# Recommendation tower on one core: each sample's pairwise products moved to one of four column tiles of TensorE, eight groups to a PSUM bank

## The chip, the cores and the metric

One core of a Trainium2 chip runs the whole program. The metric is device time in microseconds (us). The kernel before was run three times; a further run was profiled.

## The reference

For each of 2048 samples, 26 rows of 128 numbers are taken from 26 tables and stand beside a dense row. All pairwise dot products of these 27 rows and the dense row itself go through a small network of three layers.

```python
e = jnp.stack([tbl_0[ids[:, 0]], ..., tbl_25[ids[:, 25]]], axis=1)
sd = jnp.einsum('bfd,bd->bf', sparse_values, dense_features)
ss = jnp.einsum('bfd,bgd->bfg', sparse_values, sparse_values)
pairs = ss[:, iu, ju]                     # above the diagonal
z = jnp.concatenate([dense_features, sd, pairs], axis=1)
h = jnp.concatenate([z, r_dense_features], axis=1)
h = jnp.maximum(h @ W_top1 + b_top1, 0.0)
h = jnp.maximum(h @ W_top2 + b_top2, 0.0)
y = h @ W_top3
```

## The kernel before

The batch is worked in 8 halves of 256 samples (`k` is the half), and each half in two turns `t` of 128 samples. The program of each engine is written out by hand, half after half; what ties the engines together are semaphores.

- **Rows by gather.** Eighteen tables come by indirect DMA, issued by GpSimd (POOL, L359): 18 for each turn, 288 in all, into `emb`. TensorE transposes them in five pieces (`turn`, L408, into `turn_ps`), and ScalarE (ACT) or VectorE (DVE) copies them into `embT`, where 128 partitions hold the 128 numbers of a row and the columns run over turn, group of four samples (32 groups to a turn), sample and row (32 columns to a sample, of which 27 are used).
- **Rows by one-hot.** Eight small tables lie in SBUF. DVE writes one-hot matrices (`onehot`, L804, 64 instructions to a half), TensorE multiplies them with the tables (`hot`, `look_up`, L389), ACT copies the result into `embT`. There are three one-hot buffers, so 24 of the 64 instructions of a half can be written ahead, in the half before; the other 40 wait for a buffer.
- **Products.** `gram(k, t)` (L428) makes all products of a turn. One matmul takes a group of four samples: its weights are 122 columns of `embT` (four samples, 32 columns apart), and what streams past them are the 4 x 26 columns of the same four samples. Of the four by four blocks only the four on the diagonal are wanted. Four groups fill a PSUM bank, and four banks (`hot_ps` and `dots_ps`, two each, together `DOTS_PS`) are used in turn, so a `gram` fills eight.
- **Copying out.** `dots_out` on DVE copies samples 0 and 1 of each bank (one instruction to a sample, 32 x 104), `dots_out` on ACT samples 2 and 3. Between the banks stand small pieces of other work: splits of the pair features (`pair_lo`, `pair_hi`), and one-hot instructions written ahead (`ahead`). GB is the number of banks in a `gram`, 8 before.
- **Network.** The products of a half are written to memory (`spill`) and read back sorted by pair; in the half after, `layer1`, and one later `layer2` and `layer3` (L471, L524 in `final`), are laid between the transposes.

The order on TensorE in a half from the third on is: eight `hot`, `turn(k, 0)` with layer 2, `gram(k, 0)`, layer 3, `turn(k, 1)` with layer 1, `gram(k, 1)`. In the last half layer 1 comes whole before `turn(7, 1)`, and after `gram(7, 1)` the last samples go straight through the network (`END_...`).

Of the kernel before, what the change touches and what calls it, by code (L numbers as in the profile page):

```python
# [24 lines left out]
BATCH, TABLES, D = 2048, 26, 128  # L25
HALF, TILE, SPG = 256, 128, 4
JT = TILE // SPG
# [3 lines left out]
COLS = TABLES  # L31
# [21 lines left out]
NG, NH = len(GATHERED), len(HOT)  # L53
TGROUPS = [list(range(a, min(a + 4, NG))) for a in range(0, NG, 4)]
GR = len(TGROUPS)
GB = JT // 4
UNITS = 3
HB = (NH + 1) // 2

# [54 lines left out]
def build(nc, ids_tiles, ids_hot, dense_t, tables, w1_dense, w1_pairs, b1, w2, b2, w3, spill, y):  # L114
# [4 lines left out]
    with ctx:  # L119
        def sb(name, shape, dt=fp32):  # L120
            return ctx.enter_context(nc.sbuf_tensor(name, shape, dt))
# [7 lines left out]
        dense = sb("dense", [D, HALF])  # L129
        dense_hi, dense_lo = sb("dense_hi", [D, HALF], f32r), sb("dense_lo", [D, HALF], f32r)  # L130
        emb = sb("emb", [128, 2, NG * D])
        embT = sb("embT", [D, 2, JT, SPG, ROWS])
        onehot = sb("onehot", [128, UNITS, HOT_CH, HALF], f32r)
        hot_hi = sb("hot_hi", [HOT_K, NH, HOT_CH * D], f32r)
        hot_lo = sb("hot_lo", [HOT_K, NH, HOT_CH * D], f32r)
# [70 lines left out]

            return embT[:, slot, :, :, first:first + count]

        def dots_part(t, b, s):

            at = t * JT + 4 * b
            return dots[32 * s:min(32 * s + 32, PACKED), :, at:at + 4]

        def dots_bank(b, s):
            v = DOTS_PS[b % 4][32 * s:min(32 * s + 32, PACKED), :].rearrange("p (g c) -> p c g", g=4)
            return v[:, s * 32:s * 32 + COLS, :]

        jobs = [(n % RAW, HOT_K, HOT_CH * D, hot_hi[:, n, :], hot_lo[:, n, :]) for n in range(NH)]
        jobs.append((2, 128, M1 * H2, w2_hi[:, :], w2_lo[:, :]))
# [151 lines left out]
        def _(pe):  # L371
# [40 lines left out]
            def gram(k, t):  # L412

                done = turned_before(GR * (t + 1))
                if t == 1:
                    pe.wait_ge(turned_v, TURNS.count("v") * k + done[0])
                pe.wait_ge(turned_a, TURNS.count("a") * k + done[1])
                pe.wait_ge(dense_in, k + 1)
                pe.wait_ge(hot_in, HB * (k + 1) + 2)
                for b in range(GB):  # L420
                    u = t * GB + b
                    if u >= 4 or k:
                        pe.wait_ge(dots_v, 2 * GB * k + u - 3)
                        pe.wait_ge(dots_a, 2 * GB * k + u - 3)
                    for m in range(4):
                        group = embT[:, t, 4 * b + m, :, :]
                        out = DOTS_PS[b % 4][0:PACKED, m * 128:(m + 1) * 128].rearrange("p (s c) -> p s c", s=SPG)
                        mm = nc.tensor.matmul(out[:, :, 0:COLS], group.rearrange("d s r -> d (s r)")[:, 1:PACKED + 1],  # L428
                                              group[:, :, 0:COLS], start=True, stop=True)
                    mm.then_inc(dots_full, 1)  # L430

            def misc_bank(q, i):
# [211 lines left out]
        def _(act):  # L644
            def copy(out, in_):
                return nc.scalar.activation(out, in_, ACT.Copy)  # L646

            def split(j):
                data = staged(act, j)
                copy(jobs[j][3], data).then_inc(split_hi, 1)  # L650
# [14 lines left out]
            def dots_out(k, t, between={}):  # L665
                if k and t == 0:
                    act.wait_ge(s_spill, 16 * SPG * k)
                for b in range(GB):
                    if b in between:
                        between[b]()  # L670
                    act.wait_ge(dots_full, 2 * GB * k + t * GB + b + 1)
                    for s in (2, 3):
                        out = copy(dots_part(t, b, s), dots_bank(b, s))
                    out.then_inc(dots_a, 1)

            def pair_hi(q, i):
                act.wait_ge(s_fetch, 16 * FETCHES * (q + 1))
# [16 lines left out]
            def layer2_out(q):  # L694
                misc_wait(act, q, LAYER2)
                for m in range(M2):
                    out = nc.scalar.activation(h2[:, m, :], misc_ps[LAYER2 % 2][:, m * HALF:(m + 1) * HALF],
                                               ACT.Relu, bias=b2s[:, m:m + 1])
                out.then_inc(misc_a, 1)

            def dense_hi_out(k):
                act.wait_ge(s_dense, 16 * (k + 1))
                copy(dense_hi[:, :], dense[:, :]).then_inc(dense_split_hi, 1)

            def first_half():
# [12 lines left out]
                hot_out(0, 3)  # L718
                act.wait_ge(split_lo, TJ)
                dots_out(0, 0, {3: lambda: split(TJ + 2), 4: lambda: dense_hi_out(0)})  # L720
                turn_out(0, 1, 0, GR)
                split(FOLD)
                dots_out(0, 1)

            def half(k):
                q, p, last = k - 1, k - 2, k == NHALF - 1
                if p >= 0:
                    layer1_hi(p, 0)
                    layer1_hi(p, 1)
                for b in range(HB):  # L730
                    hot_out(k, b)
                turn_out(k, 0, 0, GR)
                dots_out(k, 0, {0: lambda: p < 0 or layer2_out(p), 2: lambda: pair_hi(q, 0), 4: lambda: pair_hi(q, 1)})
                if last:
                    for i in range(2):
                        layer1_out(q, i)
                        layer1_hi(q, i)
                    dense_hi_out(k)
                    turn_out(k, 1, 0, GR)
                    dots_out(k, 1, {1: lambda: layer2_out(q)})  # L740
                else:
                    turn_out(k, 1, 0, 4)
                    layer1_out(q, 0)
                    turn_out(k, 1, 4, GR)
                    dots_out(k, 1, {1: lambda: layer1_out(q, 1), 3: lambda: dense_hi_out(k)})

            for j in range(4):
                split(j)
# [28 lines left out]
        def _(dve):  # L777
            def copy(out, in_):
                return nc.vector.tensor_copy(out, in_)  # L779
# [40 lines left out]
            def dots_out(k, t, between={}, ahead={}):  # L820
                if k and t == 0:
                    dve.wait_ge(s_spill, 16 * SPG * k)
                for b in range(GB):
                    if b in between:
                        between[b]()
                    dve.wait_ge(dots_full, 2 * GB * k + t * GB + b + 1)
                    for s in (0, 1):
                        out = copy(dots_part(t, b, s), dots_bank(b, s))
                    out.then_inc(dots_v, 1)
                    if b in ahead:  # L830
                        one_hot_ahead(*ahead[b])

# [23 lines left out]
            def first_half():  # L856
                dense_rows(0)
                for n in range(UNITS, NH):
                    one_hot_again(0, n)
                    split(n)  # L860
                split(TJ)
                dve.wait_ge(s_ids, 16)
                stage_next(0, 0)
                dve.wait_ge(s_cast[0], 32)
                dve.wait_ge(hot_done, NH)
                split(TJ + 1)
                dots_out(0, 0, {3: lambda: split(TJ + 2)}, {b: (b - 4, 1) for b in range(4, GB)})
                dve.wait_ge(s_raw[jobs[FOLD][0]], landed(jobs[FOLD][0], FOLD))
                v = raw[jobs[FOLD][0]]
                nc.vector.tensor_tensor(v[:, 0:H1], v[:, 0:H1], v[:, H1:2 * H1], ALU.add).then_inc(s_fold, 1)  # L870
                one_hot_ahead(4, 12)
                for g in range(GR):
                    if TURNS[GR + g] == "v":
                        turn_copy(dve, copy, 0, 1, g)
                        if g == 1:
                            dense_lo_out(0)
                stage_next(0, 1)
                split(FOLD)
                dve.wait_ge(split_lo, NJ)
                nc.vector.memset(feats[:, 2, :], 0.0).then_inc(feats_clear, 1)  # L880
                dots_out(0, 1, {}, {b: (16 + b, 1) for b in range(GB)})

            def half(k):
                q, p, last = k - 1, k - 2, k == NHALF - 1
# [10 lines left out]
                if not last:  # L895
# [2 lines left out]
                    one_hot_ahead(0, 8)  # L898
                    stage_next(k, 0)
                    one_hot_ahead(8, 4)  # L900
                dots_out(k, 0, {3: lambda: pair_lo(q, 0), 5: lambda: pair_lo(q, 1)},
                         {} if last else {b: (12 + i, 1) for i, b in enumerate((0, 1, 6, 7))})
                if p >= 0:
                    result(p)
                if last:
# [7 lines left out]
                            one_hot_ahead(*((16, 4) if g == 1 else (20, 4)))  # L913
                if not last:
                    stage_next(k, 1)
                dots_out(k, 1, {} if last else {4: lambda: dense_lo_out(k)})
                if last:
                    result(q)

            nc.vector.memset(rows(0, SLOTS, ROWS - SLOTS), 0.0).then_inc(hot_in, 1)  # L920
            nc.vector.memset(rows(1, SLOTS, ROWS - SLOTS), 0.0).then_inc(hot_in, 1)
            nc.vector.memset(ids_sb[:, 2 * NHALF:, :], 0)
# [99 lines left out]
```

## Time and profile before

| | |
|---|---|
| three runs | median 403.58 us, 403.39 to 403.71 |
| the profiled execution | 402.44 us, of which the span from the first to the last instruction is 400.5 us |
| matmul busy | 360.1 us, 90% of the span |
| DVE, ACT, POOL busy | 283.0, 183.0, 278.1 us |
| mean granted TensorE clock | 0.981 |

A busy share says that an engine had instructions under way, not that the end waits for it; matmul rows overlap, and what one matmul costs is the distance from its start to the next one's.

### The profile page before, as it was taken

Reading aid. Unit: us, or ns where it says so; the run is one execution under the profiler, and the core shown is the slowest. Engines: PE = TensorE matmul, PEld = TensorE weight load, DVE = VectorE, ACT = ScalarE, POOL = GpSimd, SP = SyncE. Lnnn points to the kernel's source line nnn. Section 1 sums busy time; section 2 is a strip of 40 time slices with the busy share of each in tenths; the row PEclk is TensorE's granted clock in tenths of the full one; section 3 lists DMA queues with packets and bytes.
Section 4 is the critical chain, followed back from the end, with each engine's and each line's share of the span. In section 5 each row is a group of like instructions: output and inputs, shape, how many; then the busy total and the mean of one; then the engine's idle time right before and its main releaser. Section 6 shows DMA issues by size and latency. Waiting matters only on the chain.

```text
span 400.5 us, 8371 instructions
## 1 busy us (share of the span) xinstructions
PE 360.1 (90%) x3001; PEld 350.2 (87%) x3001; DVE 283.0 (71%) x909; ACT 183.0 (46%) x494; POOL 278.1 (69%) x295
## 2 busy tenths in 40 slices
PE   0766849989999999999999999999999999999897
PEld 0755839969998999899998999899998999899797
DVE  5997487979588757958588757959497857914343
ACT  2345524145542736245532736155523745164542
POOL 6777777777777777777777777777777777775000
PEclk9999687999999999999999999999999999999999
DMA  7995511642354133431353134331354135331000
GB/s 193 264 242 180 182 54 53 177 120 87 93 140 142 58 89 106 121 123 52 106 145 133 55 93 120 101 123 55 105 139 137 56 94 134 89 122 47 13 2 1
DMA packets 39654, 43.53 MB, mean 109 GB/s; under 512 B 26709, under 2 KB 31086, under 8 KB 39615
## 3 DMA queue, kind: packets, MB, share of 16 engines
q1 hardware_dynamic: 30399, 24.12, 21.0%
q0 software_dynamic: 9216, 18.89, 16.8%
q8 instruction: 24, 0.39, 0.4%
q14 instruction: 15, 0.12, 0.1%
HBM read 38.13 MB, written 4.85 MB: 107 GB/s over the span
## 4 chain that ended last, share of the span: by engine, by line
PE 59%; DVE 31%; ACT 4%; DMA 3%; issue 2%; SPq 1%; DVEq 0%
DVE onehot L804 26%; PE misc_ps L471 15%; PE hot_ps L428 14%; PE dots_ps L428 14%; PE turn_ps L408 7%; PE hot_ps L389 4%; DMA h<-tbl 3%; DVE h_lo L783 2%; PE misc_ps L524 2%; ACT h_hi L646 1%; DVE hot_lo L783 1%; ACT embT L646 1%; DMA pairs_all<-w_pairs 1%; ACT dots L646 1%; PE hot_ps L471 1%
## 5 line engine op out<-in xcount | busy, mean ns | idle before, releaser
L359 POOL DMA_INDIRECT emb<-tbl,index x288 | 277.3, 963 | 89.3 <-issue 86.6
L804 DVE TENSOR_SCALAR onehot<-ids_cast,row_id 125x256 fp32r<-125x256 int32 x512 | 161.7, 383 | 16.9 <-PE hot_ps L389 12.5
L389 PE MATMUL hot_ps<-onehot,hot_hi 125*128 125x256 f32 x512 | 129.2, 292 | 23.3 <-DVE hot_lo L783 16.9
L389 PE MATMUL hot_ps<-onehot,hot_lo 125*128 125x256 f32 x512 | 125.4, 284 | 0.0
L389 PEld LDWEIGHTS hot_ps<-onehot,hot_hi 125*128 125x128 f32 x512 | 98.7, 193 | 29.1 <-issue 18.8
L389 PEld LDWEIGHTS hot_ps<-onehot,hot_lo 125*128 125x128 f32 x512 | 98.9, 193 | 0.0
L646 ACT ACTIVATE embT<-hot_ps 128x256 f32<-128x256 f32 x64 | 28.1, 520 | 89.5 <-PE hot_ps L389 89.5
L428 PE MATMUL hot_ps<-embT 128*122 128x104 f32 x512 | 63.2, 278 | 4.3 <-ACT embT L646 3.6
L428 PEld LDWEIGHTS hot_ps<-embT 128*122 128x122 f32 x512 | 60.5, 196 | 5.2 <-issue 3.6
L779 DVE COPY dots<-hot_ps 32x104 f32<-32x104 f32 x128 | 32.8, 256 | 43.1 <-PE hot_ps L428 41.5
L428 PE MATMUL dots_ps<-embT 128*122 128x104 f32 x512 | 61.2, 273 | 0.0
L428 PEld LDWEIGHTS dots_ps<-embT 128*122 128x122 f32 x512 | 58.8, 191 | 0.0
L646 ACT ACTIVATE embT<-turn_ps 128x512 f32<-128x512 f32 (+1 forms) x64 | 39.4, 652 | 28.4 <-PE turn_ps L408 28.2
L408 PE MATMUL turn_ps<-ident,emb 128*128 128x128 f32 x288 | 40.8, 277 | 8.3 <-DVE embT L779 4.9
L646 ACT ACTIVATE dots<-hot_ps 32x104 f32<-32x104 f32 (+1 forms) x128 | 31.8, 249 | 33.1 <-PE hot_ps L428 31.7
L408 PEld LDWEIGHTS turn_ps<-ident,emb 128*128 128x128 f32 x288 | 32.9, 144 | 10.8 <-issue 10.7
L779 DVE COPY dots<-dots_ps 32x104 f32<-32x104 f32 x128 | 32.8, 256 | 12.6 <-PE dots_ps L428 11.0
L646 ACT ACTIVATE dots<-dots_ps 32x104 f32<-32x104 f32 (+1 forms) x128 | 31.8, 249 | 14.6 <-PE dots_ps L428 13.1
L471 PE MATMUL misc_ps<-pairs_lo,w1p_hi 128*128 128x256 f32 (+1 forms) x84 | 23.7, 282 | 0.0
L471 PE MATMUL misc_ps<-pairs_hi,w1p_hi 128*128 128x256 f32 (+1 forms) x84 | 23.7, 282 | 0.0
L471 PE MATMUL misc_ps<-pairs_hi,w1p_lo 128*128 128x256 f32 (+1 forms) x84 | 23.5, 280 | 0.0
L783 DVE TENSOR_TENSOR h_lo<-h,h_hi 128x256 fp32r<-128x256 f32 x32 | 12.3, 420 | 11.1 <-ACT h_hi L646 11.0
(111 smaller groups left out, 328.2 us busy)
## 6 DMA issues: line engine op xcount, KB each, us to landing
ids_cast<-ids_hot SPq DMA_DIRECT2D x9, 640.0 KB, 4.4
spill<-dots SPq DMA_DIRECT2D x28, 169.0 KB
emb<-tbl,index POOLq DMA_INDIRECT x288, 2.5
ids_cast<-ids_hot SPq DMA_DIRECT2D x8, 384.0 KB, 3.7
dots<-tbl SPq DMA_DIRECT2D x3, 448.0 KB
pairs_all<-tbl SPq DMA_DIRECT2D x3, 448.0 KB
dense<-dense_t SPq DMA_DIRECT2D x9, 128.0 KB
h<-tbl SPq DMA_DIRECT2D x2, 448.0 KB
```

Of the source, the lines that this page charges most:

```text
L359: pool.indirect_dma_start(emb[:, t, n * D:(n + 1) * D], None, tables[table], bass.IndirectOffsetOnAxis(index[:, t, table:table + 1], 0)).t ...
L389: mm = nc.tensor.matmul(out, part[:, c * D:(c + 1) * D], onehot[0:HOT_K, unit, c, :], start=(c == 0 and part is high), stop=(c == HOT_CH - ...
L408: mm = nc.tensor.transpose(turn_ps[u % 2][:, m * 128:(m + 1) * 128], emb[:, t, n * D:(n + 1) * D], ident[:, :])
L428: mm = nc.tensor.matmul(out[:, :, 0:COLS], group.rearrange("d s r -> d (s r)")[:, 1:PACKED + 1], group[:, :, 0:COLS], start=True, stop=True)
L471: mm = nc.tensor.matmul(out, w, x, start=start and n == 0, stop=stop and n == len(terms) - 1)
L524: mm = nc.tensor.matmul(ps[:, a:a + 1], h2[:, c, a * 128:(a + 1) * 128], w3s[:, c:c + 1], start=(c == 0), stop=(c == M2 - 1))
L646: return nc.scalar.activation(out, in_, ACT.Copy)
L779: return nc.vector.tensor_copy(out, in_)
L783: return nc.vector.tensor_tensor(out, full, high, ALU.subtract)
L804: out = nc.vector.tensor_scalar(onehot[0:HOT_K, n % UNITS, c, :], ids, row_id[0:HOT_K, c:c + 1], None, ALU.is_equal)
```

## The change

Each sample gets a matmul of its own: 32 weight columns, 26 streamed columns, written to 32 PSUM partitions by one of the four column tiles (`tile_position=(0, 32 * s)`). The products of a group then lie under each other in 32 columns instead of side by side in 128, so that a bank takes eight groups in half its width, a `gram` fills four banks, and one copy of 64 partitions by 208 numbers on each of DVE and ACT empties a bank. The tables that lay other work between the banks are rewritten for four banks; they hold the same work. `embT` gets one column more, zeroed, because the weights of a sample start one column on.

```diff
+GPB = 8
+GB = JT // GPB
-        embT = sb("embT", [D, 2, JT, SPG, ROWS])
+        embT_all = sb("embT_all", [D, 2 * JT * SPG * ROWS + 1])
+        embT = embT_all[:, 0:2 * JT * SPG * ROWS].rearrange("d (t j s r) -> d t j s r", t=2, j=JT, s=SPG)
...
-        def dots_bank(b, s):
-            v = DOTS_PS[b % 4][32 * s:min(32 * s + 32, PACKED), :].rearrange("p (g c) -> p c g", g=4)
-            return v[:, s * 32:s * 32 + COLS, :]
+        def dots_bank(b, side):
+            v = DOTS_PS[b % 4][64 * side:64 * side + 64, 0:GPB * 32].rearrange("p (g c) -> p c g", g=GPB)
+            return v[:, 0:COLS, :]
...
-                    for m in range(4):
-                        group = embT[:, t, 4 * b + m, :, :]
-                        out = DOTS_PS[b % 4][0:PACKED, m * 128:(m + 1) * 128].rearrange("p (s c) -> p s c", s=SPG)
-                        mm = nc.tensor.matmul(out[:, :, 0:COLS], group.rearrange("d s r -> d (s r)")[:, 1:PACKED + 1],
-                                              group[:, :, 0:COLS], start=True, stop=True)
+                    for m in range(GPB):
+                        for s in range(SPG):
+                            one = ((t * JT + GPB * b + m) * SPG + s) * ROWS
+                            mm = nc.tensor.matmul(DOTS_PS[b % 4][32 * s:32 * s + 32, m * 32:m * 32 + COLS],
+                                                  embT_all[:, one + 1:one + 1 + ROWS], embT_all[:, one:one + COLS],
+                                                  start=True, stop=True, tile_position=(0, 32 * s))
                     mm.then_inc(dots_full, 1)
...
-                    for s in (2, 3):
-                        out = copy(dots_part(t, b, s), dots_bank(b, s))
-                    out.then_inc(dots_a, 1)
+                    copy(dots_part(t, b, 1), dots_bank(b, 1)).then_inc(dots_a, 1)
...
-                dots_out(k, 0, {3: lambda: pair_lo(q, 0), 5: lambda: pair_lo(q, 1)},
-                         {} if last else {b: (12 + i, 1) for i, b in enumerate((0, 1, 6, 7))})
+                dots_out(k, 0, {2: lambda: pair_lo(q, 0), 3: lambda: pair_lo(q, 1)},
+                         {} if last else {b: (12 + b, 1) for b in range(GB)})
```

On TensorE, `gram(2, 0)` stands so in the program before, behind the last two transposes of `turn(2, 0)` (a row with "x3" stands for three instructions; the name in front of the arrow is the bank):

```order
L408 MATMUL turn_ps<-ident,emb 128x128
L428 MATMUL hot_ps<-embT 122x4x26 [waits dots_v,hot_in,dots_a,dense_in,turned_a]
L428 MATMUL hot_ps<-embT 122x4x26 x3
L428 MATMUL hot_ps<-embT 122x4x26 [waits dots_a,dots_v]
L428 MATMUL hot_ps<-embT 122x4x26 x3
L428 MATMUL dots_ps<-embT 122x4x26 [waits dots_a,dots_v]
L428 MATMUL dots_ps<-embT 122x4x26 x3
L428 MATMUL dots_ps<-embT 122x4x26 [waits dots_a,dots_v]
L428 MATMUL dots_ps<-embT 122x4x26 x3
```

These are its first four banks of eight. The same place of the changed program:

```order
L410 MATMUL turn_ps<-ident,emb 128x128
L430 MATMUL hot_ps<-embT_all 32x26 [waits hot_in,dots_v,dense_in,dots_a,turned_a,turned_v]
L430 MATMUL hot_ps<-embT_all 32x26 x31
L430 MATMUL hot_ps<-embT_all 32x26 [waits dots_a,dots_v]
L430 MATMUL hot_ps<-embT_all 32x26 x31
L430 MATMUL dots_ps<-embT_all 32x26 [waits dots_a,dots_v]
L430 MATMUL dots_ps<-embT_all 32x26 x31
L430 MATMUL dots_ps<-embT_all 32x26 [waits dots_a,dots_v]
L430 MATMUL dots_ps<-embT_all 32x26 x31
```

That is the whole `gram`: 128 small matmuls in four banks of 32, where 32 large ones stood in eight banks of four.

On DVE, `dots_out` of a `gram(k, 0)` in the steady part, with the one-hots and the splits between its copies, stands so before:

```order
L779 COPY dots<-hot_ps 32x26x4 x2
L804 TENSOR_SCALAR onehot<-ids_cast,row_id 125x256
L779 COPY dots<-hot_ps 32x26x4 x2
L804 TENSOR_SCALAR onehot<-ids_cast,row_id 125x256
L779 COPY dots<-dots_ps 32x26x4 x2
L783 TENSOR_TENSOR pairs_lo<-pairs_all,pairs_hi 128x512
L779 COPY dots<-dots_ps 32x26x4 x2
L779 COPY dots<-hot_ps 32x26x4 x2
L783 TENSOR_TENSOR pairs_lo<-pairs_all,pairs_hi 105x256
L779 COPY dots<-hot_ps 32x26x4 x2
L779 COPY dots<-dots_ps 32x26x4 x2
```

And so in the changed program:

```order
L780 COPY dots<-hot_ps 64x26x8
L805 TENSOR_SCALAR onehot<-ids_cast,row_id 125x256
L780 COPY dots<-hot_ps 64x26x8
L805 TENSOR_SCALAR onehot<-ids_cast,row_id 125x256
L784 TENSOR_TENSOR pairs_lo<-pairs_all,pairs_hi 128x512
L780 COPY dots<-dots_ps 64x26x8
L805 TENSOR_SCALAR onehot<-ids_cast,row_id 125x256
L784 TENSOR_TENSOR pairs_lo<-pairs_all,pairs_hi 105x256
L780 COPY dots<-dots_ps 64x26x8
L805 TENSOR_SCALAR onehot<-ids_cast,row_id 125x256
```

Sixteen copies have become four; the two splits and the four one-hots are the same, in other gaps.

## Rows read from the trace of the kernel before

**Rows 1.** The page's busy times and the clock over 40 slices of the span

```profile
PE 360.1 (90%) x3001; PEld 350.2 (87%) x3001; DVE 283.0 (71%) x909; ACT 183.0 (46%) x494; POOL 278.1 (69%) x295
...
PEclk9999687999999999999999999999999999999999
```

**Rows 2.** Chain that ended last: start us, us, what; one steady half

```profile
223.13 1.69 PE hot_ps L428 x16
...
229.94 0.81 PE misc_ps L524 x8
...
243.59 1.72 PE dots_ps L428 x16
246.60 0.83 DVE h_lo L783 x2
...
250.39 9.95 DVE onehot L804 x32
260.38 2.18 PE hot_ps L389 x16
```

**Rows 3.** Weight loads in order of time: start us, us from first start to last end

```profile
41.74 3.38 PEld L428 LDWEIGHTS hot_ps<-embT 128*122 128x122 f32 x16 [3.26 <-issue]
...
193.63 1.80 PEld L428 LDWEIGHTS hot_ps<-embT 128*122 128x122 f32 x16
195.35 1.79 PEld L428 LDWEIGHTS dots_ps<-embT 128*122 128x122 f32 x16
...
397.45 0.97 PEld L524 LDWEIGHTS misc_ps<-w3s,h 128*128 128x128 f32 x8 [0.79 <-DVE h L945]
```

**Rows 4.** Groups by line and form: busy us, mean ns of one, idle before

```profile
L428 PE MATMUL hot_ps<-embT 128*122 128x104 f32 x512 | 63.2, 278 | 4.3 <-ACT embT L646 3.6 <-DVE embT L779 0.5 <-issue 0.2
L428 PE MATMUL dots_ps<-embT 128*122 128x104 f32 x512 | 61.2, 273 | 0.0
```

**Rows 5.** Line 465's and line 524's own answers: ns shortest/median/longest of one

```profile
L465 PEld LDWEIGHTS misc_ps<-ident,pairs_all x4: 112/112/112, 388.9 to 389.2; 128*64 128x64 f32 x4
L524 PEld LDWEIGHTS misc_ps<-w3s,h x64: 186/192/192, 140.6 to 398.2; 128*128 128x128 f32 x64
L428 PEld LDWEIGHTS dots_ps<-embT x512: 187/187/330, 45.0 to 383.8; 128*122 128x122 f32 x171
```

**Rows 6.** Weight loads right behind a wait, in order of time

```profile
32.30 0.42 PEld L408 LDWEIGHTS turn_ps<-ident,emb 128*128 128x128 f32 x4 [1.31 <-issue]
```

**Rows 7.** Groups by line and form: the copies on DVE and ACT

```profile
L779 DVE COPY dots<-dots_ps 32x104 f32<-32x104 f32 x128 | 32.8, 256 | 12.6 <-PE dots_ps L428 11.0
...
L646 ACT ACTIVATE dots<-dots_ps 32x104 f32<-32x104 f32 x64 | 15.9, 248 | 13.9 <-PE dots_ps L428 13.1
...
L779 DVE COPY embT<-turn_ps 128x512 f32<-128x512 f32 x16 | 11.6, 726 | 5.9 <-PE turn_ps L408 5.7
...
L646 ACT ACTIVATE embT<-turn_ps 128x256 f32<-128x256 f32 x16 | 6.4, 401 | 6.8 <-PE turn_ps L408 6.7
```

**Rows 8.** ACT in order of time behind the end of a gram

```profile
156.26 0.51 ACT L646 ACTIVATE dots<-dots_ps 32x104 f32<-32x104 f32 x2 [0.34 <-PE dots_ps L428]
156.80 1.15 ACT L646 ACTIVATE h_hi<-h 128x512 fp32r<-128x512 f32 x2
```

**Rows 9.** POOL in order of time: the first, two near 322, and the last gather

```profile
3.36 1.10 POOL L359 DMA_INDIRECT emb<-tbl,index  x1 [1.78 <-DMA index<-ids_tiles]
...
322.04 0.94 POOL L359 DMA_INDIRECT emb<-tbl,index  x1 [0.30 <-issue]
...
367.21 0.94 POOL L359 DMA_INDIRECT emb<-tbl,index  x1 [0.30 <-issue]
```

**Rows 10.** The page's DMA issues: the gathers, median us to landing

```profile
emb<-tbl,index POOLq DMA_INDIRECT x288, 2.5
```

**Rows 11.** PE in order of time: the last transposes of turn (6, 1)

```profile
324.47 0.44 PE L408 MATMUL turn_ps<-ident,emb 128*128 128x128 f32 x2
```

**Rows 12.** Chain that ended last: the last transposes of turn (7, 1)

```profile
376.34 0.22 PE turn_ps L408 x2
```

More of the change, by code:

```diff
@@ L55 @@
 GR = len(TGROUPS)
-GB = JT // 4
+GPB = 8
+GB = JT // GPB
 UNITS = 3
@@ L207, in rows, with dots_part @@
             return embT[:, slot, :, :, first:first + count]
-        def dots_part(t, b, s):
-            at = t * JT + 4 * b
-            return dots[32 * s:min(32 * s + 32, PACKED), :, at:at + 4]
-        def dots_bank(b, s):
-            v = DOTS_PS[b % 4][32 * s:min(32 * s + 32, PACKED), :].rearrange("p (g c) -> p c g", g=4)
-            return v[:, s * 32:s * 32 + COLS, :]
+        def dots_part(t, b, side):
+            at = t * JT + GPB * b
+            return dots[64 * side:64 * side + 64, :, at:at + GPB]
+        def dots_bank(b, side):
+            v = DOTS_PS[b % 4][64 * side:64 * side + 64, 0:GPB * 32].rearrange("p (g c) -> p c g", g=GPB)
+            return v[:, 0:COLS, :]
         jobs = [(n % RAW, HOT_K, HOT_CH * D, hot_hi[:, n, :], hot_lo[:, n, :]) for n in range(NH)]
@@ L719, in first_half @@
                 act.wait_ge(split_lo, TJ)
-                dots_out(0, 0, {3: lambda: split(TJ + 2), 4: lambda: dense_hi_out(0)})
+                dots_out(0, 0, {1: lambda: split(TJ + 2), 2: lambda: dense_hi_out(0)})
                 turn_out(0, 1, 0, GR)
@@ L732, in half @@
                 turn_out(k, 0, 0, GR)
-                dots_out(k, 0, {0: lambda: p < 0 or layer2_out(p), 2: lambda: pair_hi(q, 0), 4: lambda: pair_hi(q, 1)})
+                dots_out(k, 0, {0: lambda: p < 0 or layer2_out(p), 1: lambda: pair_hi(q, 0), 2: lambda: pair_hi(q, 1)})
                 if last:
@@ L744, in half @@
                     turn_out(k, 1, 4, GR)
-                    dots_out(k, 1, {1: lambda: layer1_out(q, 1), 3: lambda: dense_hi_out(k)})
+                    dots_out(k, 1, {1: lambda: layer1_out(q, 1), 2: lambda: dense_hi_out(k)})
             for j in range(4):
@@ L826, in dots_out @@
                     dve.wait_ge(dots_full, 2 * GB * k + t * GB + b + 1)
-                    for s in (0, 1):
-                        out = copy(dots_part(t, b, s), dots_bank(b, s))
-                    out.then_inc(dots_v, 1)
+                    copy(dots_part(t, b, 0), dots_bank(b, 0)).then_inc(dots_v, 1)
                     if b in ahead:
@@ L866, in first_half @@
                 split(TJ + 1)
-                dots_out(0, 0, {3: lambda: split(TJ + 2)}, {b: (b - 4, 1) for b in range(4, GB)})
+                dots_out(0, 0, {1: lambda: split(TJ + 2)}, {2: (0, 2), 3: (2, 2)})
                 dve.wait_ge(s_raw[jobs[FOLD][0]], landed(jobs[FOLD][0], FOLD))
@@ L880, in first_half @@
                 nc.vector.memset(feats[:, 2, :], 0.0).then_inc(feats_clear, 1)
-                dots_out(0, 1, {}, {b: (16 + b, 1) for b in range(GB)})
+                dots_out(0, 1, {}, {b: (16 + 2 * b, 2) for b in range(GB)})
             def half(k):
@@ L915, in half @@
                     stage_next(k, 1)
-                dots_out(k, 1, {} if last else {4: lambda: dense_lo_out(k)})
+                dots_out(k, 1, {} if last else {3: lambda: dense_lo_out(k)})
                 if last:
                     result(q)
+            nc.vector.memset(embT_all[:, 2 * JT * SPG * ROWS:], 0.0)
             nc.vector.memset(rows(0, SLOTS, ROWS - SLOTS), 0.0).then_inc(hot_in, 1)
```

## The prediction, made before the changed kernel ran

> **What bounds the kernel now.** I read the page first: matmuls are under way for 90% of the span, and the granted clock is at full speed in all but a few early slices [rows 1]. A busy share does not say that the end waits for TensorE, so I went to the chain that ended last. A steady half shows there as TensorE from the first product of a `gram` to the last (223.13 to 229.94 and again up to 245.3), then a stretch in which ACT and DVE hold it up (the split of the hidden layer and 40 one-hots, 245.3 to 260.38), then TensorE again [rows 2]. So the products lie on the chain all the way, 6.81 us for one `gram`, and 16 of them make 109 us; DVE is on the chain only behind a `gram`, never inside one.
>
> Inside a `gram` the time is set by weight loads. A group of four samples gives two matmul records (1024 for 512 groups) [rows 4], each with its own weight load. Sixteen weight loads of 122 columns start 1.72 us apart (193.63 to 195.35), 0.107 us each [rows 3]. Layer 3 shows that what streams past does not matter: its weights are 128 columns, it streams one column where the products stream 104, and its eight loads take (0.97 - 0.19) / 7 = 0.111 us each [rows 3, 5]. A load itself lasts 187 ns with 122 columns and 192 with 128, 0.83 ns for a column [rows 5]; take that from 0.107 us and 5 to 6 ns are left that do not depend on columns. At the half clock of the early slices the first `gram` pays (3.38 - 0.33) / 15 = 0.203 us a load [rows 1, 3, 5], so what I see is array time, not the rate at which instructions are issued.
>
> There is a second bound, and it is close. POOL issues 288 gathers without a break, 3.36 to 368.15 [rows 9]; a gather lands 2.5 us after its issue [rows 10]. The gather issued at 322.04 lands at 324.5, and the last transposes of turn (6, 1) start at 324.47 [rows 9, 11]: by then TensorE has used up all the lead that the gathers had. The last gather lands at 369.7, its transposes stand at 376.34 [rows 9, 12]. Nothing that TensorE saves before 324.5 can reach the end, and after it at most 6.6 us can until the last transposes.
>
> **The change, part by part.**
>
> *The products.* A `gram` had 32 x 2 = 64 records; it will have 128 x 2 = 256, if an fp32 matmul still makes two. Each loads 32 columns and streams 26. By the law of the rows, 0.83 x 32 + 5.5 = 32 ns a record: 256 x 32 = 8.2 us for a `gram`, against 6.8. The columns loaded hardly change (4 x 32 for 122); the fixed part is paid four times as often. So +1.4 us for each of 16, **+22 us**.
>
> The trace has no matmul on a column tile and no weight load this small, so both ends have to be bounded. From above: records come no faster than they do now, 0.107 us, since no row shows a steady distance below that; then a `gram` is 27.4 us and the kernel 329 us slower. The row that speaks against such a floor is the one behind a wait: four loads of transposes in 0.42 us with 140 ns for the last leave 0.28 us for three distances, and as two of them are the ordinary 0.11 the first is about 0.06 [rows 6]. So a load and its matmul can be issued within 0.06 us, which is a nearer upper end: 256 x 0.056 = 14.3 us, +120 us in all. From below: the loads of four tiles run beside each other, and only something like a fourth of the column time is left, 8 to 10 ns a record, 2.5 us a `gram`. Loads of 64 columns last 112 ns where 122 take 187 [rows 5], so time does fall with columns. I take 32 ns, the value on the line through the two rows of steady loads, and keep both ends.
>
> One rule of the Trainium skill would move this term. In "TensorE: Matmul & The Clock Gate", LDWEIGHTS (loading the stationary operand), it gives a load as its columns over 1.2 GHz, without a fixed part. The rows are a little above it (0.107 us where it gives 0.102 for 122 columns), and 32 columns would cost 26.7 ns: 6.8 us for a `gram`, no change at all.
>
> *Into and out of the column tiles.* Each `gram` now begins and ends with a change of the array's shape. No row shows one. Nothing is the lower end; the upper end is an emptied pipeline, one load and one matmul in full instead of the usual distance, 0.19 + 0.27 - 0.11 = 0.35 us [rows 4, 5], 32 times, 11 us. The exits of `gram(k, 1)` are covered, since TensorE waits there for one-hots anyway. I take **+3 us**.
>
> *Copies.* 512 copies of 32 x 104 at 256 and 249 ns become 128 of 64 x 208. With 726 ns for 512 numbers on DVE and 401 for 256 on ACT [rows 7], a copy costs 256 + 104 x 1.15 = about 0.37 us on DVE and 0.35 on ACT: for each engine 64 x 0.37 = 24 us instead of 65. These 41 us lie beside TensorE. Before, DVE's 16 copies took 4.1 us of a `gram` of 6.8, and with the one-hots and splits between them it kept up; now four copies take 1.5 us beside the same pieces. The 41 us become worth something only where the chain leaves TensorE: behind `gram(k, 1)`, where ACT's last two copies (156.26 to 156.77) stand ahead of the split of the hidden layer [rows 8]. One copy of 0.35 there for 0.51 saves 0.16 us, six or seven times: **-1 us**. A larger bank is handed over later, but only the last bank of a `gram` is waited for, and that is at its end in both programs.
>
> *Waits for banks.* A bank is now filled once in a `gram`, and its copy has a whole `gram` to finish. `hot(k + 1)` takes the first two banks of `gram(k, 1)`, which are copied while the third and fourth fill. The wait costs nothing unless a `gram` falls to the few us that DVE's copies and the pieces between them take.
>
> *Work laid between banks.* The same one-hots and splits stand in four gaps instead of eight; as many are written ahead (24), so the 40 behind `gram(k, 1)` stay. The zeroed column is one short instruction before the first one-hot.
>
> *The first half* runs at half clock in parts; a column costs double there, and +1.4 us may be +2.7 in one `gram`. I put +1 us for it and leave POOL's slack unused, for a slower TensorE does not meet it.
>
> **Sum:** 402.4 + 22 + 3 - 1 + 1 = 427 us against the profiled execution. The median of the three runs is 1.1 us above that execution, so 428; I say **427**.
>
> **The rivals.**
>
> *Faster: the four tiles load and multiply beside each other.* It needs no more than that the load of tile 1 need not wait for that of tile 0. The price is capped by the gathers. If a record takes 10 ns, the two `gram` between 324.5 and 376.34 give back 8.6 us, of which 6.6 count, and `gram(7, 1)` gives 4.3: 11 us, less the changes of shape, 393. At 22 ns (5.6 us) it is 3 x 1.2 = 3.6 us, 399. It decides below 26.6 ns a record (6.81 / 256). For it: TensorE's loads and matmuls already overlap. Against it: in every row, loads follow each other at the time of their columns. The Trainium skill, "TensorEngine Tiling (Array Packing)", Key Properties, states that different tiles can load and multiply in parallel; by that this rival would hold. Chance 0.28, at 397.
>
> *No change:* 26 to 27 ns a record with nothing for the change of shape, or a small gain met by it. 403.5, chance 0.05.
>
> *Much slower: instructions are the bound.* 4096 matmul records and as many loads replace 1024 of each. If a load and its matmul cannot be issued in less than 45 to 56 ns, a `gram` takes 11.5 to 14.3 us, and the kernel 478 to 523 us. For it: the quickest pair in the trace is 56 ns [rows 6]. Against it: that pair had a load of 128 columns to do, which may be what took the time. "Instruction Overhead" on the tiling page of the Trainium skill gives each matmul about 60 cycles however little it streams and advises against tiling a small dimension; no row here is short enough to show it; with two passes to a record that would be 50 ns, an estimate from that page. Chance 0.19, at 500.
>
> *The clock falls.* Small matmuls leave most of the array idle, and the clock did drop in this trace after TensorE had been idle. A `gram` at 1.2 GHz would be 16.4 us instead of 8.2: 131 us more, about 555. Against it: it has stayed at full speed since the first half. Chance 0.05.
>
> **How the numbers follow.** The likeliest case, 28 to 40 ns a record, has 0.43 and a range of its own of 406 to 458 us; 427 is its value. Faster by over 0.2% (0.8 us, about what a measurement of this kernel can tell from no change) has 0.28, within it 0.05, slower 0.43 + 0.19 + 0.05 = 0.67. The range must reach into both sides: from 396, which leaves out the strongest overlap, to 512, which leaves out the slow end of the issue bound and the clock. The rest outside is about 2 in 10.
>
> **What would show it.** The distance between weight loads of the new products at full clock: 32 ns by the sum, under 26.6 by the first rival, 45 and more by the third. A `gram` of 8.2 us on the chain, with copies of about 0.37 us, waits for copies still absent, and POOL waiting nowhere for long. The granted clock in a `gram` tells the fourth. I am wrong if the loads of different tiles overlap, if a record has a price that does not depend on its columns and is above 14 ns or so, or if fp32 on a column tile makes other than two records.

## The result, and the profile after

The changed kernel takes 408.8 us (median of four runs, 407.4 to 410.1) beside 403.6 us for the kernel before: a ratio of 1.0127, interval 1.0086 to 1.0168. It is slower by 1.3%, where 427 us were forecast. The profiled execution took 410.1 us, with a span of 408.1. The page of the changed kernel:

```profile
PE 324.3 (79%) x6073; PEld 302.7 (74%) x6073; DVE 236.0 (58%) x718; ACT 141.1 (35%) x302; POOL 285.8 (70%) x295
...
PEclk9999668996999988998899989999999989998969
...
q8 instruction: 48, 0.79, 0.8%
...
L361 POOL DMA_INDIRECT emb<-tbl,index x288 | 285.0, 990 | 89.4 <-issue 86.0
...
L780 DVE COPY dots<-dots_ps 64x208 f32<-64x208 f32 x32 | 11.7, 365 | 22.4 <-PE dots_ps L430 22.2
L649 ACT ACTIVATE dots<-dots_ps 64x208 f32<-64x208 f32 x32 | 10.8, 338 | 29.1 <-PE dots_ps L430 28.3
```

And the two rows of the page of before that answer to it and were not shown yet:

```profile
q8 instruction: 24, 0.39, 0.4%
...
L359 POOL DMA_INDIRECT emb<-tbl,index x288 | 277.3, 963 | 89.3 <-issue 86.6
```

TensorE has 36 us less work under way than in [rows 1], and yet the kernel is slower. Three things have grown: the 288 gathers take 7.7 us more, twice as many 16 KB packets of instructions are fetched, and the clock drops again and again where it had stayed up. The weight loads in order of time show the first surprise (start, us from first start to last end):

```profile
366.13 1.53 PEld L430 LDWEIGHTS dots_ps<-embT_all 128*32 128x32 f32 x118 [0.97 <-issue]
...
371.00 0.19 PEld L474 LDWEIGHTS misc_ps<-dense_hi,w1d_hi 128*128 128x128 f32 x1
...
371.94 0.33 PEld L474 LDWEIGHTS misc_ps<-pairs_lo,w1p_hi 128*128 128x128 f32 x1
...
383.84 1.26 PEld L430 LDWEIGHTS hot_ps<-embT_all 128*32 128x32 f32 x128 [0.35 <-issue]
```

A load lasts about 0.11 us, but the next starts long before it has ended: (1.53 - 0.11) / 117 = 12 ns apart in one stretch, (1.26 - 0.11) / 127 = 9 ns in another, where [rows 3] had 107 ns for nearly four times the columns and the sum expected 32. Without interruptions a `gram` would take 256 x 10 = 2.6 us. It does not, as the chain that ended last shows (a stretch from the last turn of half 6 on):

```profile
326.48 2.44 DMA emb<-tbl,index
...
331.61 0.64 PE turn_ps L410 x2
...
338.67 1.22 issue
339.88 1.21 PE dots_ps L430 x52
...
365.25 0.87 issue
366.13 1.27 PE dots_ps L430 x88
...
368.75 0.86 issue
369.61 7.49 PE misc_ps L474 x48
...
385.52 1.99 issue
387.50 1.17 PE dots_ps L430 x73
388.68 1.81 PE misc_ps L527 x8
```

Each `gram` holds a pause of 0.9 to 2.2 us in which TensorE waits for nothing that the profile shows ("issue"). With it, a steady `gram` takes 4.2 to 5.2 us from its first matmul's start to its last one's (4.8 on the chain for the last, 383.87 to 388.68, where [rows 2] had 6.8). The same stretch of the chain of before:

```profile
324.57 0.34 PE turn_ps L408 x2
...
364.51 5.81 PE misc_ps L471 x48
...
384.12 0.82 PE misc_ps L524 x8
```

Two sums can be read from the two chains. Up to the last transposes of turn (6, 1) the changed kernel has lost 7.0 us (331.61 against 324.57), and there the chain has just come out of the wait for a gather (326.48). From there to the end of the span it takes 76.5 us where before took 75.9: three faster `gram` give back some 6 us, but the layer 1 block takes 1.7 us more, the pause ahead of it 0.9, layer 3 1.0, and other pieces the rest. Those are pieces at the lower of the two clock levels, 1.2 GHz: a load of layer 1 goes from 0.19 to 0.33 us between 371.00 and 371.94, after TensorE had stood still for 0.87 and 0.86 us. The mean granted clock is 0.933 instead of 0.981, which is (1 - 0.933) x 2 x 408 = 55 us at 1.2 GHz instead of 15.

The waits agree with both (us in total, times, longest); among those of before there is none for a gather:

```profile
PEld turn_ps L410 <- DMA emb<-tbl,index: 24.9, 9, 4.6
...
PE turn_ps L410 <- DMA emb<-tbl,index: 22.5, 8, 4.4
...
PEld dots_ps L430 <- issue: 21.5, 20, 2.1
```

POOL still issues its gathers without a break, as in [rows 9], but single ones are stretched, from 0.94 us to as much as 1.75 from 80 us on. POOL in order of time, inside a `gram`:

```profile
181.45 0.95 POOL L361 DMA_INDIRECT emb<-tbl,index  x1 [0.31 <-issue]
182.70 1.73 POOL L361 DMA_INDIRECT emb<-tbl,index  x1 [0.30 <-issue]
184.74 0.94 POOL L361 DMA_INDIRECT emb<-tbl,index  x1 [0.30 <-issue]
```

What DVE does at that moment:

```profile
182.94 0.68 DVE L784 TENSOR_TENSOR pairs_lo<-pairs_all,pairs_hi 128x512 fp32r<-128x512 f32 x1
```

From 80 us on, 16 of the 40 gathers that overlap a split with two SBUF inputs take more than 1 us; of the 191 others, 11. Over all gathers, what lies above 0.944 us comes to 13.1 us, against 5.5 before. Of the growth 5.3 us come from 80 us on, and 2.4 us ahead of it, nearly all in one gather of the first half, which stands beside twelve one-hots (and the last 0.14 us of an addition ahead of them), not beside a split:

```profile
48.88 3.42 POOL L361 DMA_INDIRECT emb<-tbl,index  x1 [0.30 <-issue]
48.94 3.23 DVE L805 TENSOR_SCALAR onehot<-ids_cast,row_id 125x256 fp32r<-125x256 int32 x12
```

### The profile page after: what moved, and what is told of

Read it like the earlier page. It is cut to its first block, busy times and chain, and to the rows that moved or that the text cites. A ratio compares the mean times of both kernels' runs of the same rounds, so it can differ in the third digit from the quotient of the medians.

```text
span 408.1 us, 14068 instructions
## 1 busy us (share of the span) xinstructions
PE 324.3 (79%) x6073; PEld 302.7 (74%) x6073; DVE 236.0 (58%) x718; ACT 141.1 (35%) x302; POOL 285.8 (70%) x295
## 4 chain that ended last, share of the span: by engine, by line
PE 35%; POOL 26%; DVE 20%; issue 12%; DMA 5%; ACT 1%; POOLq 0%; DVEq 0%
POOL emb L361 26%; DVE onehot L805 18%; PE misc_ps L474 13%; PE hot_ps L391 6%; PE turn_ps L410 5%; DMA emb<-tbl,index 4%; PE dots_ps L430 4%; PE hot_ps L430 3%; DVE h_lo L784 2%; PE misc_ps L527 1%; PE hot_ps L474 1%; PE dots_ps L474 1%; PE turn_ps L474 1%; ACT h_hi L649 0%; PE misc_ps L452 0%
## 5 line engine op out<-in xcount | busy, mean ns | idle before, releaser
L361 POOL DMA_INDIRECT emb<-tbl,index x288 | 285.0, 990 | 89.4 <-issue 86.0
L410 PE MATMUL turn_ps<-ident,emb 128*128 128x128 f32 x288 | 46.0, 293 | 29.7 <-DMA emb<-tbl,index 22.5
L649 ACT ACTIVATE embT_all<-hot_ps 128x256 f32<-128x256 f32 x64 | 28.3, 524 | 93.0 <-PE hot_ps L391 86.4
L649 ACT ACTIVATE embT_all<-turn_ps 128x512 f32<-128x512 f32 (+1 forms) x64 | 39.2, 651 | 37.1 <-PE turn_ps L410 37.0
L430 PE MATMUL dots_ps<-embT_all 128*32 128x26 f32 x2048 | 31.7, 201 | 19.7 <-issue 19.0
L430 PEld LDWEIGHTS dots_ps<-embT_all 128*32 128x32 f32 x2048 | 26.6, 116 | 23.4 <-issue 21.5
L780 DVE COPY dots<-hot_ps 64x208 f32<-64x208 f32 x32 | 11.6, 364 | 44.0 <-PE hot_ps L430 43.9
L430 PE MATMUL hot_ps<-embT_all 128*32 128x26 f32 x2048 | 28.6, 197 | 5.6 <-ACT embT_all L649 3.9
L430 PEld LDWEIGHTS hot_ps<-embT_all 128*32 128x32 f32 x2048 | 24.4, 112 | 10.7 <-issue 6.4
L780 DVE COPY embT_all<-turn_ps 128x512 f32<-128x512 f32 x16 | 11.5, 719 | 36.1 <-PE turn_ps L410 36.0
L685 ACT ACTIVATE h<-misc_ps,b1s 128x256 f32<-128x256 f32 x28 | 11.7, 470 | 38.7 <-PE misc_ps L474 38.6
L780 DVE COPY dots<-dots_ps 64x208 f32<-64x208 f32 x32 | 11.7, 365 | 22.4 <-PE dots_ps L430 22.2
```

Source lines behind the costliest of these rows:

```text
L361: pool.indirect_dma_start(emb[:, t, n * D:(n + 1) * D], None, tables[table], bass.IndirectOffsetOnAxis(index[:, t, table:table + 1], 0)).t ...
L410: mm = nc.tensor.transpose(turn_ps[u % 2][:, m * 128:(m + 1) * 128], emb[:, t, n * D:(n + 1) * D], ident[:, :])
L430: mm = nc.tensor.matmul(DOTS_PS[b % 4][32 * s:32 * s + 32, m * 32:m * 32 + COLS], embT_all[:, one + 1:one + 1 + ROWS], embT_all[:, one:one ...
L685: out = nc.scalar.activation(h1[:, m * HALF:(m + 1) * HALF], misc_ps[(LAYER1 + i) % 2][:, m % 2 * HALF:(m % 2 + 1) * HALF], ACT.Relu, bias ...
```

## The experiments

The kernel before ran beside each group: 403.1 us (the first three), 402.5 (the next four), 403.4 and 402.4.

### Column tiles alone

Four groups to a bank and two copies of 32 x 104 on each engine, as before; only the matmuls go to column tiles. With it the pieces between banks stand as before too. Against the changed kernel:

```diff
-GPB = 8
-GB = JT // GPB
+GB = JT // 4
...
-                    copy(dots_part(t, b, 1), dots_bank(b, 1)).then_inc(dots_a, 1)
+                    for s in (2, 3):
+                        out = copy(dots_part(t, b, s), dots_bank(b, s))
+                    out.then_inc(dots_a, 1)
...
```

> The column tiles alone, with four groups to a bank, the two copies of 32 x 104 per engine and the order of DVE and ACT as in the kernel before. All theories agree that gathers pace the changed kernel: its last gather ends 7.8 us later than before, and what follows it takes as long as before (32 us). They differ in what stretches the gathers (13.1 us over 0.944 us each, 5.5 before). Theory A, the two-input splits on DVE, which now fall together with the gathers' own phase: the splits are still here, 10 to 13 us over, 405 to 410 us. Theory B, TensorE's instruction fetches, twice as many: still here, 405 to 410 us. Theory C, the new order on DVE (a one-hot right ahead of a split) and the larger copies: gone, about 5.5 us over, 400 to 403 us.

Measured: 413.2 us (408.4 to 413.7), ratio 1.021, interval 1.014 to 1.028. No theory had the time; the gathers came out as Theory C had them, as short as before (276.9 us in all), and TensorE waits 0.9 us for them in all. Yet it is slower, with a mean clock of 0.900 and two pauses in the last `gram`. Its chain there:

```profile
385.82 2.24 issue
388.06 1.02 PE hot_ps L429 x60
...
389.98 1.66 issue
```

So the column tiles alone can make the kernel slower with no help from the gathers; what its trace has more of are pauses and time at the lower clock ((1 - 0.900) x 2 x 411 = 82 us). Behind a `gram(k, 1)` there is also a new trail: the products end sooner than ACT's 16 copies of 0.25 us, of which fourteen stand in the chain from 336.19 to 340.35 us, with one split between them. That is where the other half of the change, fewer and larger copies, can be worth something. The medians of the two kernels differ by 4.4 us, but their ranges overlap and gathers, pauses and clock differ as well, so the copies' share is not shown.

### Two tiles instead of four

Two samples to a matmul, 64 columns, on two column tiles: 64 matmuls to a `gram` instead of 128. Eight groups still fill a bank; the copies are two of 32 x 208 on each engine.

```diff
-                        for s in range(SPG):
+                        for s in range(0, SPG, 2):
...
+                            out = DOTS_PS[b % 4][32 * s:32 * s + 64, m * 64:m * 64 + 64].rearrange("p (s c) -> p s c", s=2)
+                            mm = nc.tensor.matmul(out[:, :, 0:COLS], embT_all[:, one + 1:one + 1 + 2 * ROWS],
+                                                  embT[:, t, GPB * b + m, s:s + 2, 0:COLS],
...
```

> Two samples to a column tile of 64 columns: 64 matmuls in a gram instead of 128, hence half of the added instructions, the copies as two of 32 x 208 for each engine and bank. Records per gram 128. If loads on different tiles overlap by half, a gram is 128 x 28 ns = 3.6 us plus a stall for instructions of at most 1 us. Theory A: gathers still stretched where splits meet them, 404 to 410 us. Theory B: half of the added fetches and so half of the added stretch, 402 to 406 us. Theory C: as A, since the order on DVE stays, 405 to 410 us.

Measured: 397.8 us (397.3 to 398.8), ratio 0.987, interval 0.984 to 0.990. It beats both kernels, and all three ranges (402 to 410) lay above it. A `gram` is steady at 3.9 us on the chain (3.7 from its first start to its last) with no pause in it. Its chain, and its weight loads in order of time:

```profile
326.24 0.43 PE turn_ps L410 x2
...
357.32 2.00 PE hot_ps L431 x64
359.32 1.87 PE dots_ps L431 x64
```

```profile
357.25 1.95 PEld L431 LDWEIGHTS hot_ps<-embT_all 128*64 128x64 f32 x64
```

Its records are 29 ns apart ((1.95 - 0.14) / 63), about three times as far as with four tiles, but there are half as many. As the two tiles take turns, each of them gets a record every 58 ns. From the last transposes of turn (6, 1) to the end it takes 395.5 - 326.2 = 69.3 us where both other kernels take 76: in this stretch the saving arrives whole. Ahead of it, it still waits for gathers (21.9 us), but they are hardly stretched (277.7 us in all), though splits and one-hots stand on DVE in the changed kernel's order; so that order alone, Theory C, does not stretch them. Only 32 packets of instructions are fetched.

### Splits with one input

The splits of pair and dense features read one operand from SBUF instead of two. They write zeros, so the low parts are left out of the result.

```diff
-                rest(low, full, high).then_inc(pairs_ready, 1)
+                nc.vector.tensor_scalar(low, full, 0.0, None, ALU.mult).then_inc(pairs_ready, 1)
...
-                rest(dense_lo[:, :], dense[:, :], dense_hi[:, :]).then_inc(dense_split, 1)
+                nc.vector.tensor_scalar(dense_lo[:, :], dense[:, :], 0.0, None, ALU.mult).then_inc(dense_split, 1)
```

> The changed kernel with the three splits that lie in the grams (low part of the pair features and of the dense rows) replaced by a multiplication of the full values with zero, one input instead of two; this leaves the low parts out of the computation. Theory A: gathers in the grams are no longer stretched, 5 to 7 us over 0.944 each instead of 13, last gather near 369 to 370, 400 to 403 us. Theories B and C: the stretch stays, 407 to 410 us.

Measured: 406.2 us (404.6 to 407.0), ratio 1.008, interval 1.005 to 1.011. The gathers, on its page:

```profile
L361 POOL DMA_INDIRECT emb<-tbl,index x288 | 278.9, 968 | 89.4 <-issue 86.3
```

They take 6 us less than after the change, close to before; the last transposes of turn (6, 1) start at 325.70 us instead of 331.61. But the two profiled executions differ by 5.5 us where the medians differ by 2.6, and 3.6 of the 6 us lie ahead of 80 us: the gather of 3.42 us is gone, and it stood beside one-hots that the edit does not touch. From 80 us on, what lies above 0.944 us falls from 7.4 to 4.8 us, where before had 2.1. In the medians 2.6 us of the 5.1 us loss are gone (2.0 against the runs beside it), less than Theory A had and more than the others. So the splits stretch the gathers, and that is worth at most about half of the loss. Whether it is the second input is not shown: the new splits are also shorter (0.41 us for 0.67), and gathers of 1.36 to 1.47 us still stand beside them. With gathers nearly as quick as before, the products still save nothing.

### Half of the gathers left out, before and after

From the second half of samples on, every second table is not gathered. The same edit in the kernel before, in the changed one, in the one with two tiles, and (run later) in the tile-by-tile order shown below.

```diff
+                    if k is not None and n % 2:
+                        continue
...
```

> The kernel before, but from the second half of samples on only every second table is gathered (the odd tables' rows stay those of an earlier sample, so the output is not the reference's). Theory G (after the change the gathers set the pace, before it TensorE did): the kernel before hardly gains, 400 to 404 us, since its TensorE waits little for gathers. Rival P (the gathers paced the kernel before as well): it falls by over 5 us, below 398 us.

> The changed kernel with the same half of the gathers left out. Theory G: the products on four tiles do save about 2 us in each of the steady grams, and the time falls well below the run beside it of the kernel before with half gathers, to 375 to 395 us, with the stalls of about 1.3 us in each gram still there. Rival P (instruction fetch and the clock alone ate the saving, the gathers had no part): within 3 us of the changed kernel with all gathers, 403 to 410 us.

> Two column tiles of 64 with half of the gathers left out. Theory G: it too was paced by the gathers, and falls from 398 to 365 to 385 us. Theory F (a gram of half as many instructions is held up less by the fetch of instructions): it stays ahead of four column tiles with half gathers by 5 us or more. Rival: the two are within 3 us, and what made two tiles faster lay with the gathers alone.

> The tile-by-tile order of the products together with half of the gathers left out, beside the changed kernel with half gathers (379.2 us). Theory G (the speed of the records is worth something only where the gathers do not set the pace): grams of 6.6 us instead of 4.8 cost 16 times up to 1.8 us here, 388 to 400 us, close to the 391.4 us of the kernel before with half gathers. Rival (the records' speed is given back at once to the stalls for instructions and the clock, with or without gathers): within 4 us of 379 us.

| products | us, all gathers | us, half of them | `gram`, half of them: us from first to last start | mean clock, half |
|---|---|---|---|---|
| before | 403.6 | 391.4 (389.7 to 391.4) | 6.7 | 0.982 |
| four tiles, tile by tile | 409.9 | 392.0 (390.7 to 394.5) | 6.6 to 7.4 | 0.983 |
| four tiles, taking turns (the change) | 408.8 | 379.2 (377.9 to 382.0) | 4.1 to 5.4 | 0.945 |
| two tiles | 397.8 | 356.7 (356.6 to 357.9) | 3.7 | 0.978 |

With gathers out of the way the time goes by the `gram`: the changed kernel is 12 us ahead of the one before, and 13 ahead of its own slower order. With all gathers it is behind, and the slower order costs it nothing. Theory G holds for the changed kernel. Two sizes missed. The kernel before gained 11 us, not 0 to 4, which is where the rival had it; but its TensorE had not waited for a gather. DVE's one-hots became quicker, from a mean of 383 ns to 354 (last section), and TensorE's waits for them, 6.3 us in 20 with all gathers, are gone. And two tiles went below their range, to 22.5 us ahead of four. Against that stand the pauses, still there in every `gram` of the changed kernel. Its waits with half of the gathers:

```profile
PEld dots_ps L432 <- issue: 23.9, 19, 2.1
...
PEld hot_ps L432 <- issue: 5.9, 12, 3.8
```

With two tiles no `gram` has such a pause, and the clock is at 1.2 GHz for (1 - 0.978) x 2 x 354 = 16 us instead of 41. How the 22.5 us divide between pauses and clock was not tried.

### What the pause is

48 more transposes, 96 instructions, at TensorE's start.

```diff
+            for _ in range(48):
+                nc.tensor.transpose(misc_ps[0][:, 0:128], ident[:, :], ident[:, :])
```

> The changed kernel with 48 more transposes at TensorE's start (96 instructions with their weight loads, whose result is not used). Theory F (the stall in each gram is the fetch of 16 KB of instructions, so it stands at fixed numbers in the instruction stream): the stall of 0.9 to 2.2 us moves to 48 records earlier in every gram, 406 to 412 us. Rival (the stall belongs to a bank, a copy or a column tile): it stands at the same record of the gram as before the shift.

Measured, one run: 409.6 us. PE in order of time, the last `gram` of the changed kernel:

```profile
383.87 1.34 PE L430 MATMUL hot_ps<-embT_all 128*32 128x26 f32 x128 [0.18 <-issue]
385.06 0.45 PE L430 MATMUL dots_ps<-embT_all 128*32 128x26 f32 x32
387.50 1.17 PE L430 MATMUL dots_ps<-embT_all 128*32 128x26 f32 x96 [1.99 <-issue]
```

And of the shifted one:

```profile
380.46 1.24 PE L430 MATMUL hot_ps<-embT_all 128*32 128x26 f32 x113 [0.17 <-issue]
384.15 0.40 PE L430 MATMUL hot_ps<-embT_all 128*32 128x26 f32 x15 [2.46 <-issue]
384.32 1.72 PE L430 MATMUL dots_ps<-embT_all 128*32 128x26 f32 x112
387.85 0.43 PE L430 MATMUL dots_ps<-embT_all 128*32 128x26 f32 x16 [1.81 <-issue]
```

The pause moved from behind 160 records to behind 113, 48 less one; in the first two `gram` it moved by 48 (198 to 150, 175 to 127). It has left the third bank for the second, so it belongs to no bank, copy or tile. A second pause came into this `gram` 127 records later. Counted over all of TensorE's instructions, each pause, in both kernels, ends at number 193 or 194 of a run of 256, and within 1.2 to 1.6 us after the end of a packet on the instruction queue. 12,395 instructions (twice 6073 and 249 of its sequencer) in 48 packets of 16 KB are some 256 to a packet. Theory F holds: the pause is the supply of instructions. A `gram` of 512 instructions uses two packets in some 3 us; while it is at work packets come 3.4 us apart at the closest.

### Tile by tile

The two inner loops exchanged: eight matmuls, so sixteen records, in a row go to one tile.

```diff
-                    for m in range(GPB):
-                        for s in range(SPG):
+                    for s in range(SPG):
+                        for m in range(GPB):
```

> The changed kernel with the two inner loops of the products exchanged: eight records follow each other on one column tile before the next tile's turn, instead of the four tiles taking turns. Theory A (records are fast because neighbours stand on different tiles and load and multiply beside each other): the records fall back to 25 to 35 ns apart, a gram takes 6.5 to 9 us, no stall for instructions is left because they are used up more slowly, and the time is 415 to 430 us, near what was forecast. Rival (small records are fast by their size alone): record distance 7 to 13 ns as after the change, stalls as after the change, 405 to 411 us.

Measured: 409.9 us (405.3 to 410.9), ratio 1.012, interval 1.008 to 1.017: on the time the rival's range fits, on everything else Theory A. Weight loads of a `gram` in order of time, and the first twelve of them, which are all on one tile:

```profile
364.58 3.37 PEld L430 LDWEIGHTS hot_ps<-embT_all 128*32 128x32 f32 x126
```

```profile
364.58 0.46 PEld L430 LDWEIGHTS hot_ps<-embT_all 128*32 128x32 f32 x12
```

(3.37 - 0.11) / 125 = 26.1 ns a record on average, a `gram` of 6.6 us, and no pause and no drop of the clock in any steady `gram` (mean clock 0.982). On one tile the records are (0.46 - 0.11) / 11 = 32 ns apart; the average is lower because at each change of tile a few records of the old tile and of the new one overlap. So it is the change of tile from record to record that lets them overlap. The Trainium skill, "TensorEngine Tiling (Array Packing)", Key Properties, says that different tiles can load and multiply in parallel; this pair of runs agrees, 9 to 12 ns where the tiles take turns against 32 on one tile. By the Trainium skill, "TensorE: Matmul & The Clock Gate", LDWEIGHTS (loading the stationary operand), a load takes its columns over 1.2 GHz, an estimate of 26.7 ns for 32 columns; the 32 ns between records on one tile lie above that.

That the time is nevertheless the same shows where the saving of the faster order went: the last transposes of turn (6, 1) start at 332.09 us here, 331.61 with the faster order, since both wait for gathers stretched by as much (285.3 and 285.0 us in all). In the tail behind it (76.3 us here, 76.5 there) the three faster `gram` are paid for by pauses and the clock.

## Why the prediction was wrong

**What bounds the kernel.** Right: gathers without a break as a close second bound, and nothing that TensorE saves before 324.5 reaching the end. What was missing is that this bound can itself move: it was taken as fixed, and in the profiled execution it went 7.0 us later.

**The products, +22 us: the step that failed.** "By the law of the rows ... 32 ns a record: 256 x 32 = 8.2 us for a `gram`". The law came from loads that all use the whole array. It held for the records of one tile: 32 ns apart with 32 columns, and 58 with 64, where it gives 0.83 x 64 + 5.5 = 59. What failed is the step from there to 256 x 32: it lets each record wait for the one before, though the neighbours stand on different tiles. Records that alternate between four tiles are 9 to 12 ns apart, and the `gram` fell to 4.2 to 5.2 us with its pause, so the sign of the term was wrong. The lower bound beside it, a fourth of the column time or 8 to 10 ns, is close to what was measured.

**The first rival** had the mechanism: records under 26.6 ns by tiles beside each other. Its time, 397, did not come, for two reasons that its price did not hold: gathers 7 us later, and pauses and clock that take back the `gram` behind the last of them. With two tiles, which have neither the pauses nor the stretched gathers, 397.8 us came. **The third rival** came in another form than the one priced. It looked for a price on each instruction, 45 to 56 ns; records 9 to 12 ns apart refute that. What is short is the supply of many instructions in a burst, with a pause where the next packet comes late. The fourth, the clock, came as short stretches, 40 us more at 1.2 GHz, not as the whole `gram`.

**Change of shape, +3 us:** a part of it. PE in order of time at the start of `gram(7, 0)`, after the change and before it:

```profile
363.03 0.28 PE L474 MATMUL misc_ps<-h_lo,w_hi 128*128 128x256 f32 x1
363.24 0.25 PE L430 MATMUL hot_ps<-embT_all 128*32 128x26 f32 x6
```

```profile
356.62 0.28 PE L471 MATMUL misc_ps<-h_lo,w_hi 128*128 128x256 f32 x1
356.73 0.36 PE L428 MATMUL hot_ps<-embT 128*122 128x104 f32 x2
```

The first record of a steady `gram` starts 0.21 us after the layer 2 matmul ahead of it, where before it took 0.12: some 0.09 us, which may be the change of shape, and 1.4 us if all 16 pay it. The last `gram`, where TensorE waits in both kernels, does not show it.

**Copies:** 0.365 and 0.338 us, where the rows of [rows 7] had led to 0.37 and 0.35. **Waits for banks:** none, as forecast. Four larger copies in place of sixteen may matter more than the 1 us given, once the products are fast: with tiles alone ACT's copies stand on the chain behind a `gram(k, 1)`, but how much of the 4.4 us between the two kernels that is was not shown.

**The direction**, slower, was forecast, but by a term that has the other sign; that it fits is luck. With half of the gathers the changed kernel is 12 us ahead, so it is the gathers that keep the products' saving from the end. They are also stretched, and that is part of the loss (at most about half, by the run with one-input splits); behind the last of them pauses and a lower clock use up what the products save. Why the same splits stretch the gathers in this kernel but hardly with two tiles or with tiles alone (277.7 and 276.9 us of gathers) stays open; where they fall within a gather may be the difference, and that was not tried. The twelve one-hots of the first half point that way: they begin 0.06 us after the gather that they stand beside for 3.42 us, and in the run with one-input splits 0.12 us ahead of one that takes 1.03.

## What to carry to other kernels

A price per column taken from full-array rows carried over to the records of one column tile, but not to a row of records on several: alternate the tiles and records overlap, up to the rate at which instructions arrive. So make the tiles as wide as still overlaps (64 columns here beat 32), and count the instructions of a burst against the packets that bring them. Before a saving is booked, ask whether the second bound stays where it is when the work beside it moves.

## What the runs showed that was not expected

- TensorE's instructions come in packets of 16 KB, 256 instructions each. Bursts of 512, which would take about 3 us, are broken by a pause of 0.9 to 2.2 us at a fixed place in the stream (0.35 to 2.6 in the shifted kernel); bursts of 256 in 3.7 us had none, bursts of 512 in 6.6 us and more a few of 0.4 to 0.8 us.
- DVE and the gathers hold each other up, both ways. Beside a split with two SBUF inputs a gather took 1.73 us instead of 0.94, and beside twelve one-hots in a row 3.42 us. And a one-hot takes 343 ns, or about 550 if it starts 0.5 to 0.7 us after the start of a gather; it then ends 0.11 us after the gather's end. Before, 105 of 512 one-hots were held so, with half of the gathers 26. The Trainium skill, "SBUF — State Buffer", Who interferes with whom, has GpSimd and DVE share a pair of ports under an exclusive lock; these observations fit it.
